# Cross-attention on eight cores: roundings and residual sums moved from ScalarE and GpSimd into GpSimd's transfers, context low parts to VectorE, one more bias addition to ScalarE

**Trace summary.** One profiled execution on the slowest core, in us unless ns is written; L12 is line 12 of the kernel. 1 busy time (PEld: TensorE's weight loads), 2 busy tenths in 40 slices (PEclk: granted clock), 3 DMA queues, 4 the chain that ended last, 5 costly groups with the idle time before them and its releaser, 6 DMA issues.

```text
span 136.6 us, 1538 instructions; the slowest of 8 cores (134.7 to 136.6 us)
## 1 busy us (share of the span) xinstructions
PE 128.4 (94%) x509; PEld 106.5 (78%) x509; DVE 94.6 (69%) x152; ACT 86.5 (63%) x179; POOL 47.7 (35%) x42
## 2 busy tenths in 40 slices
PE   7999999999999999999999799999999999999910
PEld 7988888888888887888887478888888988888900
DVE  0538974989999794797999969798322683224780
ACT  3668718999999691796922847691764603813640
POOL 2001000099000004503999980192094000773610
PEclk9998888888888888888888888888888888888885
DMA  4999999999108000000000296000003000021235
GB/s 119 180 293 298 318 349 343 296 260 260 62 7 300 0 0 5 0 0 0 0 0 0 29 106 254 0 0 0 0 6 148 0 0 5 0 84 70 77 131 102
DMA packets 6631, 14.00 MB, mean 103 GB/s; under 512 B 864, under 2 KB 1632, under 8 KB 6368
## 3 DMA queue, kind: packets, MB, share of 16 engines
q1 hardware_dynamic: 6480, 13.78, 34.8%
q10 hardware_dynamic: 144, 0.13, 0.3%
HBM read 11.81 MB, written 2.10 MB: 102 GB/s over the span
## 4 chain that ended last, share of the span: by engine, by line
PE 85%; DVE 9%; ACT 2%; issue 1%; DVEq 0%; POOL 0%; ACTq 0%; POOLq 0%
PE bank L254 30%; PE bank L280 14%; PE bank L420 12%; PE bank L299 9%; PE bank L346 7%; PE bank L428 3%; DVE q_squares L783 2%; DVE xT_lo L796 2%; DVE s_max L802 2%; PE bank L369 2%; PE bank L475 2%; DVE cT_in L789 1%; PE bank L400 1%; PE bank L404 1%; PE bank L319 1%; PE bank L329 1%
## 5 line engine op out<-in xcount | busy, mean ns | idle before, releaser
L1021 POOL PARTITION_ALL_REDUCE k_squares<-k_squares x2 | 6.5, 3244 | 34.6 <-DVE k_squares L783 34.6
L1026 POOL TENSOR_TENSOR c_lo<-c_in,c_hi 128x384 fp32r<-128x384 f32 x8 | 8.7, 1118 | 14.0 <-issue 7.1
L546 ACT ACTIVATE probs<-bank,s_bias 128x512 f32<-128x512 f32 x8 | 5.5, 686 | 11.4 <-DVE s_bias L804 11.3
L1042 POOL TENSOR_TENSOR y<-y,cT_in 128x512 f32<-128x512 f32 x4 | 5.1, 1282 | 18.5 <-ACT y L576 18.5
L740 DVE TENSOR_TENSOR cT_lo<-bank,cT_hi 128x512 fp32r<-128x512 f32 x6 | 4.1, 691 | 9.2 <-ACT cT_hi L483 9.2
L802 DVE TENSOR_REDUCE s_max<-bank 128x1 f32<-128x512 f32 x8 | 5.5, 687 | 5.7 <-PE bank L254 5.7
L420 PE MATMUL bank<-wv_hi,cT_hi 128*128 128x512 f32 x21 | 9.2, 438 | 0.0
L420 PE MATMUL bank<-wv_hi,cT_lo 128*128 128x512 f32 x21 | 9.1, 433 | 0.0
L420 PE MATMUL bank<-wv_lo,cT_hi 128*128 128x512 f32 x21 | 9.1, 433 | 0.0
L254 PE MATMUL bank<-pT_lo,c_hi 128*128 128x512 f32 x20 | 8.7, 433 | 0.0
L254 PE MATMUL bank<-pT_hi,c_hi 128*128 128x512 f32 x20 | 8.7, 433 | 0.0
(11 more groups left out here) (167 smaller groups left out, 381.9 us busy)
## 6 DMA issues: line engine op xcount, KB each, us to landing
c_in<-in_ctx_rows SPq DMA_DIRECT2D x2, 768.0 KB, 7.3
y<-in_w_out SPq DMA_DIRECT2D x4, 256.0 KB, 8.2
q_raw<-in_w_text SPq DMA_DIRECT2D x4, 256.0 KB, 9.6
xT_in<-in_x_cols SPq DMA_DIRECT2D x4, 256.0 KB, 9.6
probs<-in_x_cols SPq DMA_DIRECT2D x4, 256.0 KB, 10.7
y<-in_x_rows SPq DMA_DIRECT2D x1, 1024.0 KB, 9.6
xT_in<-in_x_rows SPq DMA_DIRECT2D x1, 1024.0 KB, 5.9
out_rows<-y SPq DMA_DIRECT2D x4, 256.0 KB, 2.5
```

The lines of the kernel that those rows point to most:

```text
L1021: nc.gpsimd.partition_all_reduce(audio.squares[:, 1, :], audio.squares[:, 0, :], P, bass.bass_isa.ReduceOp.add).then_inc(audio.summed, 1)
L1026: nc.gpsimd.tensor_tensor(lo, whole, f(hi), ALU.subtract).then_inc(made, 1)
```

**Old kernel.**

- time, median of 3 runs: 137.95 us (137.75 to 138.82)
- the profiled execution's own time: 138.85 us
- its span (slowest core, core 4): 136.6 us
- spans of the eight cores: 134.7 to 136.6 us
- granted TensorE clock, mean of a core: 0.817 to 0.824 of full speed
- busy: TensorE matmul: 128.4 us (94%)
- busy: VectorE: 94.6 us (69%)
- busy: ScalarE: 86.5 us (63%)
- busy: GpSimd: 47.7 us (35%)
- chain that ended last, by engine: PE 85%, DVE 9%, ACT 2%, issue 1%

**Task.**

```python
def layer_norm(x, gamma, beta):
    mu = jnp.mean(x, axis=-1, keepdims=True)
    var = jnp.mean(jnp.square(x - mu), axis=-1, keepdims=True)
    return (x - mu) * jax.lax.rsqrt(var + EPS) * gamma + beta

text_p = jnp.einsum('bld,dh->blh', H_l, W_text) + b_text      # H_l = x
audio_p = jnp.einsum('bsd,dh->bsh', H_a, W_audio) + b_audio   # H_a = ctx_768
Q = layer_norm(text_p, g1, beta1)
K = layer_norm(audio_p, g2, beta2)
V = audio_p
scores = jnp.einsum('blh,bsh->bls', Q, K) * scale             # scale = 1 / sqrt(512)
alpha = jax.nn.softmax(scores, axis=-1)
H_hyper = jnp.einsum('bls,bsh->blh', alpha, V)
H_hyper = jnp.einsum('blh,hk->blk', H_hyper, W_out) + b_out
return layer_norm(H_hyper + H_l, g_out, beta_out)
```

**Change tried.** Five things move, and the result that is computed stays the same.

- The high parts of the second text (`xT1_hi`) and of both contexts (`c_hi`) are no longer made by ScalarE from a loaded copy; GpSimd issues transfers from HBM whose destination is float32r, so that they arrive rounded. The second text's is one transfer of 1 MB with one semaphore instead of four chunks.
- The additions of `b_out` to `res_sum` and of `res_sum` to both residuals are accumulating transfers issued by GpSimd instead of GpSimd's tensor additions; `res_row` is gone.
- The low parts of the first context go from GpSimd to VectorE.
- The third bias addition (chunk 2) of both texts goes from VectorE to ScalarE.
- The order of VectorE's and ScalarE's lists changes between the `wv` product and the first batch's probabilities; the second audio's statistics lie in bank S[3] instead of R[2], so the wait for its norm moves from the fourth scores tile to the first transposes.

```diff
@@ -56,7 +56,7 @@
         wv_hi, wv_lo = sb("wv_hi", [P, KD, H], f32r), sb("wv_lo", [P, KD, H], f32r)
 
         res_parts = sb("res_parts", [P, H])
-        res_sum, res_row = sb("res_sum", [P, H]), sb("res_row", [P, H])
+        res_sum = sb("res_sum", [P, H])
 
         ident, ones = sb("ident", [P, P]), sb("ones", [P, P])
 
@@ -128,7 +128,7 @@
         s_cT1 = [sem(f"cT_of_batch1_landed{c}") for c in range(KD)]
         s_c_in = [sem(f"c_of_batch{b}_landed") for b in range(BATCHES)]
         s_x_in = [sem(f"x_of_batch{b}_landed") for b in range(BATCHES)]
-        s_b_row, s_rows, s_cols = sem("residual_row_landed"), sem("output_rows_landed"), sem("cols_landed")
+        s_rows, s_cols = sem("output_rows_landed"), sem("cols_landed")
 
         s_ones, s_const, s_ident0, s_ident = (
             sem("ones_made"), sem("constants_made"), sem("identity_cleared"), sem("identity_made"))
@@ -147,8 +147,8 @@
         s_xThi1, s_xTlo1, s_cThi1, s_cTlo1 = (
             sem("xT_hi_of_batch1_made"), sem("xT_lo_of_batch1_made"), sem("cT_hi_of_batch1_made"), sem("cT_lo_of_batch1_made"))
         s_cThi_first = sem("cT_hi_first_chunk_made")
-        s_chi, s_clo = sem("c_hi_made"), sem("c_lo_made")
-        s_xres = sem("x_plus_res")
+        s_chi, s_clo = [sem(f"c_hi_of_batch{b}_landed") for b in range(BATCHES)], sem("c_lo_made")
+        s_xres = [sem(f"x_plus_res_of_batch{b}") for b in range(BATCHES)]
 
         class Side:
 
@@ -169,7 +169,7 @@
         text = Side("text", xT_in, xT_hi, xT_lo, wt_hi, wt_lo, KH, q_raw_of, q_squares, qT_hi_of, qT_lo_of, 0, G1,
                     BETA1, (R, S), (R[3], R[3]))
         audio = Side("audio", cT_in, cT_hi, cT_lo, wa_hi, wa_lo, KD, k_raw_of, k_squares, kT_hi_of, kT_lo_of, 1, G2,
-                     BETA2, (S, R), (S[3], R[2]))
+                     BETA2, (S, R), (S[3], S[3]))
 
         s_smm, s_smax, s_sbias, s_exp, s_pinv = (
             sem("scores_product"), sem("scores_max"), sem("scores_bias"), sem("exp_made"), sem("p_inv_made"))
@@ -216,7 +216,6 @@
             sp.wait_ge(s_waTlo, KH)
             sp.dma_start(c_in[:, :, :], ctx_rows[0, :, :].rearrange("p (t d) -> p t d", t=T)).then_inc(s_c_in[0], DMA)
             sp.wait_ge(s_resparts, KH)
-            sp.dma_start(res_row[:, :], b_out.rearrange("(a h) -> a h", a=1).partition_broadcast(P)).then_inc(s_b_row, DMA)
             sp.dma_start(y0[:, :, :], x_rows[0, :, :].rearrange("p (t h) -> p t h", t=T)).then_inc(s_x_in[0], DMA)
             sp.wait_ge(s_xTlo, KH)
             sp.dma_start(y_of[1][:, :, :], x_rows[1, :, :].rearrange("p (t h) -> p t h", t=T)).then_inc(s_x_in[1], DMA)
@@ -313,7 +312,7 @@
                     return
 
                 for k in ks:
-                    pe.wait_ge(s_xThi1, k + 1)
+                    pe.wait_ge(s_xThi1, DMA)
                     hi_hi, hi_lo, lo_hi = of(k)
                     nc.tensor.matmul(S[c][:, :], *hi_hi, start=(k == 0), stop=False)
                     nc.tensor.matmul(S[c][:, :], *lo_hi, start=False, stop=False)
@@ -361,8 +360,6 @@
                     pe.wait_ge(s_pclo, done(0, KD, t))
                 elif b == 0 and t == 2:
                     pe.wait_ge(text.normed, KH)
-                elif b == 0 and t == 3:
-                    pe.wait_ge(audio.normed, 2 * KH)
                 passes(scores_bank[b][t][:, :], KH, s_smm, operands, range(KH), chunk if t == 0 else lambda k: None)
 
             def transpose_prob(t, j):
@@ -376,6 +373,8 @@
                 for j in range(T):
                     if t == 0:
                         pe.wait_ge(text.biased, done(1, KH, j))
+                    if t == 0 and j == 3:
+                        pe.wait_ge(audio.normed, 2 * KH)
                     transpose_prob(t, j)
 
             def transpose_probs1():
@@ -513,10 +512,6 @@
                 act.wait_ge(s_wo_in[k], DMA)
                 cut(wo_hi[:, k, :], wo_in[:, k, :], s_wohi)
 
-            def text1_hi(c):
-                act.wait_ge(s_xT1[c], DMA)
-                cut(xT1_hi[:, c, :], xT1_in[:, c, :], s_xThi1)
-
             def square(side, b, c):
                 act.wait_ge(side.biased, done(b, KH, c))
                 nc.scalar.activation(side.squares[:, c, :], side.raw[b][c], ACT.Square).then_inc(side.squared, 1)
@@ -525,6 +520,8 @@
 
                 sums = audio.squares[:, 1, :] if side is audio else text.stats[b][:, :]
                 act.wait_ge(side.summed, done(b, 1, 0))
+                if b and side is audio:
+                    act.wait_ge(text.biased, 2 * KH)
                 nc.scalar.activation(side.stats[b][:, :], sums, ACT.Ln, scale=1.0 / H,
                                      bias=consts[:, EPSILON, 0:1]).then_inc(side.log_made, 1)
                 act.wait_ge(side.log_made, done(b, 1, 0))
@@ -535,11 +532,6 @@
                 act.wait_ge(side.normed, done(b, KH, c))
                 nc.scalar.activation(side.hi[b][c], side.raw[b][c], ACT.Identity,
                                      bias=cols[:, side.beta, c:c + 1]).then_inc(side.hi_made, 1)
-
-            def context_hi(b):
-                act.wait_ge(s_c_in[b], DMA)
-                for t in range(T):
-                    cut(c_hi[:, t, :], c_in[:, t, :], s_chi)
 
             def exps(b, t):
                 act.wait_ge(s_sbias, done(b, T, t))
@@ -577,7 +569,7 @@
                                      bias=y_bias[:, t:t + 1]).then_inc(s_yn, 1)
 
             def residual_sum1(t):
-                act.wait_ge(s_xres, done(1, T, t))
+                act.wait_ge(s_xres[1], DMA)
                 nc.scalar.activation(y_squares[:, t, :], y_of[1][:, t, :], ACT.Copy,
                                      accum_out=y_sum[:, t:t + 1]).then_inc(s_ysum1, 1)
 
@@ -664,14 +656,12 @@
             normed_hi(audio, 0, 2)
             normed_hi(audio, 0, 3)
             for c in range(KH):
-                text1_hi(c)
-            for c in range(KH):
                 square(audio, 1, c)
             add_bias(text, 0, 0)
             add_bias(text, 0, 1)
+            add_bias(text, 0, 2)
             for c in range(KH):
                 square(text, 0, c)
-            context_hi(0)
             inverse_deviation(text, 0)
             normed_hi(text, 0, 0)
             normed_hi(text, 0, 1)
@@ -679,18 +669,20 @@
             add_bias(text, 1, 0)
             normed_hi(text, 0, 3)
             add_bias(text, 1, 1)
-            inverse_deviation(audio, 1)
+            add_bias(text, 1, 2)
             for c in range(KH):
                 square(text, 1, c)
-            for c in range(KD):
-                normed_hi(audio, 1, c)
             exps(0, 0)
+            inverse_deviation(audio, 1)
             exps(0, 1)
-            normed_hi(audio, 1, 3)
+            normed_hi(audio, 1, 0)
             exps(0, 2)
+            normed_hi(audio, 1, 1)
+            normed_hi(audio, 1, 2)
             exps(0, 3)
             for j in range(T):
                 probs_hi(0, j)
+            normed_hi(audio, 1, 3)
             inverse_deviation(text, 1)
             probs_ctx_hi(0, 0)
             normed_hi(text, 1, 0)
@@ -699,7 +691,6 @@
             normed_hi(text, 1, 2)
             normed_hi(text, 1, 3)
             probs_ctx_hi(0, 2)
-            context_hi(1)
             for t in range(T):
                 residual_sum1(t)
             minus_means1()
@@ -754,14 +745,19 @@
                 rest(waT_lo[:, k, :], waT_in[:, k, :], waT_hi[:, k, :], s_waThi, k + 1, s_waTlo)
                 rest(wo_lo[:, k, :], wo_in[:, k, :], wo_hi[:, k, :], s_wohi, k + 1, s_wolo)
 
+            def context_lo0(t):
+                dve.wait_ge(s_c_in[0], DMA)
+                rest(c_lo[:, t, :], c_in[:, t, :], c_hi[:, t, :], s_chi[0], DMA, s_clo)
+
             def rest_text1(c):
-                rest(xT1_lo[:, c, :], xT1_in[:, c, :], xT1_hi[:, c, :], s_xThi1, c + 1, s_xTlo1)
+                dve.wait_ge(s_xT1[c], DMA)
+                rest(xT1_lo[:, c, :], xT1_in[:, c, :], xT1_hi[:, c, :], s_xThi1, DMA, s_xTlo1)
 
             def add_bias(side, b, c):
 
                 dve.wait_ge(side.product_made, done(b, KH, c))
-                if c == 2:
-                    dve.wait_ge(side.biased, done(b, KH, 1))
+                if c == 2 or side is text:
+                    dve.wait_ge(side.biased, done(b, KH, c - 1))
                 if b and side is text:
                     dve.wait_ge(side.lo_made, c + 1)
                 nc.vector.tensor_scalar(side.raw[b][c], side.banks[b][c][:, :], bias_cols[:, side.bias, c:c + 1],
@@ -820,7 +816,7 @@
                 if t == 0:
                     dve.wait_ge(s_pinv, b + 1)
                     if b == 0:
-                        dve.wait_ge(s_xres, T)
+                        dve.wait_ge(s_xres[0], DMA)
                     else:
                         dve.wait_ge(s_xcent, T)
                 dve.wait_ge(s_omm, done(b, T, t))
@@ -922,38 +918,45 @@
                 norm(audio, 0, c)
             first_text_lo(3)
             normed_lo(audio, 0, 0)
-            normed_lo(audio, 0, 1)
```

(86 more changed lines are left out.)

**Forecast.** TensorE was taken to bound the kernel; 137.95 us less the 0.4 us wait for the last exponential gave 137.5 us, within 136.8 to 139.2 us, with 0.74 for within 1%.

**Effect.** The edit saved 0.81% of the run time.

The changed kernel takes 137.37 us (median of 20 runs, 136.97 to 138.24) beside 138.53 us (137.75 to 139.4) for the kernel before in 20 runs. The ratio is 0.9919, with a 95% interval of 0.9897 to 0.9941: some 0.8% faster, 1.16 us between the medians.

What follows compares the result with a forecast made beforehand.

Steps and rivals of the forecast that it cites:

- That only TensorE's waits could move the end: Second batch's text projection to the end: TensorE's own work is untouched, so only its two 0.4 us waits, or new ones, count.
- the wait for the last exponential: TensorE's wait for batch 0's last exponential, 0.4 us, hanging on VectorE's late scaled maximum; claimed to go.
- That VectorE was late because GpSimd's tensor additions ran beside it: Two square additions at 67.78 us took 3.21 us beside GpSimd's residual additions; they should fall to 1.38 us, 1.8 us less.
- That 0.4 us was all that TensorE could use: At batch 0's last exponential: of about 0.8 us earlier readiness, TensorE can use 0.4 us.
- the second wait: Hand-over from the fourth transpose to ScalarE: TensorE's 0.4 us wait for the first rounded transposed probability stays.
- That the last exponential would come 0.8 us earlier: ScalarE's last exponential, begun at 75.19 us before: about 0.8 us earlier, despite VectorE's added low parts and later audio work.
- That the rounding transfer would land in time: Rounded second text, issued about 34.1 us, wanted at 46.54 us; even twice a plain transfer's 5.9 us would do.
- The way to a slower time: Rounding transfer shares its queue, lands 2 to 3 us after 46.54 us; about 140.5 us; slower by over 1% given 0.14.

**Why the prediction was right on the sign and the range, and too small.**

The forecast was 137.5 us, or 0.4 us less than the 137.95 us of before, most likely within 1%. Measured were 137.37 us and a gain of 1.16 us (ratio 0.9919), inside the range and within 1%, but nearly three times the forecast gain. That 137.37 us lies so near 137.5 us is luck: over 20 runs the kernel before took 138.53 us, 0.58 us more than the 137.95 us that the sum started from, and the larger gain made up for it.

- **That only TensorE's waits could move the end:** this step failed. About half of the gain of the profiled spans (0.75 of 1.34 us) lies behind TensorE's last matmul, though a part of that half is slow landings of stores that no run ties to the change. ScalarE's issue of the last store took 1.00 to 1.36 us in all eight cores before and takes 0.37 us after, because ScalarE's list is eight instructions shorter (182 in the trace instead of 190) and an instruction fetch no longer falls just ahead of it. Eight tiny copies added to ScalarE's list in the changed kernel brought the slow issue back in 16 cores of 16 (1.03 to 2.04 us); the same copies in the kernel before removed it in 16 of 16 (0.37 us). The sum had no term for it. Before the change its row stood in the trace: an issue of 1.21 us beside SyncE's 0.33 us for a store of the same size.
- **That the wait for the last exponential would go, for 0.4 us:** right. It was 0.4 us in the profiled core and is gone, and TensorE's path up to the last transposes became 0.44 us shorter.
- **That VectorE was late because GpSimd's tensor additions ran beside it:** right, and shown. With the residual sum alone turned into transfers and VectorE's order left as it was, the two square additions took 1.49 us instead of 3.21 us and TensorE's path from the second text's first matmul to its last group was 80.21 us, in the two cores at a granted clock of 0.82, the same as with the whole change (80.19 to 80.21 us; 80.75 to 81.35 us before). The Trainium skill ("SBUF — State Buffer", "SBUF: two separate sides") says of the ports shared by VectorE and GpSimd that a VectorE operation with two SBUF inputs and a GpSimd operation that reads SBUF exclude each other. By that rule the trace agrees: additions of two SBUF tiles grew from 0.69 to about 1.6 us, while norms that read a PSUM bank kept 0.74 us (three in 2.06 us) beside GpSimd's work. The new order brings one more such overlap: GpSimd's second all-reduce now runs from 62.93 to 66.17 us, and the VectorE addition beside it takes 2.31 us instead of 0.69 us (2.30 or 2.31 us in all eight cores):

```profile
63.41 2.31 DVE L779 TENSOR_TENSOR q_squares<-q_squares 128x512 f32<-128x512 f32 x1
```

- **That 0.4 us was all that TensorE could use:** the term was mis-sized. The gain of this path was 0.87 us in the profiled cores and 0.77 us in the mean of eight. Beside the 0.44 us, 0.22 us came in the last transpose, which stood behind the same wait, and 0.21 us in the products with the low parts of the probabilities: VectorE began those at 77.72 us, late from the same contention, and now begins at 76.25 us. The wait list did not name that delay, since it was 0.2 us; it showed in the chain as four matmuls in 1.26 us where 1.05 us is their usual time.
- **That the second wait would stay:** right, 0.4 us both times.
- **That the last exponential would come 0.8 us earlier:** near. It went from 75.19 to 74.36 us in the profiled cores; counted from TensorE's first use of the second text it was 0.6 us in the mean of the eight cores. With the residual transfers alone, and none of VectorE's new work, it was 1.2 us earlier, with no gain in TensorE's path from the further 0.6 us.
- **That the rounding transfer would land in time:** right. Issued at 34.29 us in the profiled core, it landed 7.3 us later (5.4 to 7.9 us over the eight cores), against a deadline of 46.4 us. The 5.9 us that it was compared with was the faster of two plain transfers of 1 MB in the trace of before; the other took 9.6 us. The way to a slower time, a late landing, did not happen at this clock.

The main cause of the measured 1.16 us is that GpSimd's tensor additions no longer run beside VectorE and delay it: 0.77 us of TensorE's path. A second, smaller one is that a shorter ScalarE list moves an instruction fetch away from the last store. Its issue is 0.6 us and more shorter, but of that only 0.2 to 0.5 us reach the end. In cores where all other stores landed in their usual time, the end took 8.35 us before and 8.12 us after (4 and 8 cores), 8.06 us before and 7.81 us with the copies added to the kernel before, at a full clock (4 and 8 cores), and 8.13 us changed and 8.62 us changed with the copies (8 cores each, mixed clocks). The rest of the 0.75 us at the end comes from four cores of the profile of before whose other stores landed late as well. That is not shown to come from the change: with the fast issue, too, 6 of 40 cores had such landings (2.9 us or more for one of SyncE's last two stores), and 16 of 48 with the slow one. Against the gains the start was 0.18 us later in the profiled run, which is less than the start differs from core to core (1.0 us).

How much of the whole time each is worth is less sure than that both exist. At a clock of 0.82, and in sessions of their own, the changed kernel was 0.8 us ahead of the kernel before and the changed kernel with the copies 0.6 us, which gives the issue some 0.2 us. But the residual transfers alone were only 0.2 us ahead in whole spans (134.75 against 134.95 us), less than their 0.77 us of path, and the kernel before with the copies, and so with the fast issue, was not faster (135.6 us both, 12 and 30 cores). At a full clock its ratio was 1.003 to 1.005, where TensorE was 1.7% slower (19.04 to 19.37 us for the same 84 matmuls) with the copies and their tile in place, which made the test unfit. The other parts of the change (high parts and context low parts moved, third bias addition, new order) show no gain of their own in TensorE's path at 0.82: it has 80.21 us without them. Whether they gain elsewhere stays open.

The Trainium skill ("Runtime: NRT & Kernel Launch", "Instruction fetch mechanics") says that the cost of crossing into a new block of instructions is "mostly hidden". In the middle of the lists no wait in these traces contradicts that; just ahead of the last store the issue takes 0.6 us and more longer, and 0.2 to 0.5 us of it are not hidden.

**What to carry to other kernels.**

Count what GpSimd's tensor operations do to VectorE's additions over the whole stretch in which they overlap, and follow each late VectorE result to its own reader: the first wait that goes is not the only one. Read the end of the kernel as its own stage, down to how long the issue of the last store takes; if it is far above the 0.33 to 0.37 us seen here and an instruction fetch stands ahead of it, a few instructions more or less earlier in that engine's list can move it. Look at the landings of the other stores before you credit the whole end to it, and compare spans only within one session. When instructions are added as a probe, give them no new tile ahead of others, or place it last: here 32 bytes per partition went with 1.7% of TensorE's pace at a full clock.

**What the runs showed of the hardware.**

- An instruction fetch shortly ahead of ScalarE's transfer issue goes with a slow issue. Of the 88 cores in all profiles of this study, 48 had an issue of 0.98 to 2.04 us and 40 one of 0.37 us; a fetch stood in the 1.5 us ahead of it in 46 of the 48 (in the other two it came within 0.1 us after the issue began) and in none of the 40. The number of instructions in ScalarE's list decided which: 190 in the three kernels with the slow issue, 182 or 198 in the three with the fast one. SyncE's issue of the store 0.4 us earlier was slowed too, to as much as 1.45 us instead of 0.33 us, in 27 of the 48 and in none of the 40.
- GpSimd's first tensor operation behind a partition all-reduce began 6.8 to 7.7 us after it, over seven profiles (at 63.59 us behind an all-reduce that ended at 56.45 us, in the profile of before), with nothing shown that it waited for.
- VectorE's additions of two SBUF tiles took 0.69 us alone and 1.6 us beside GpSimd's tensor additions; beside the traffic of GpSimd's transfers its two context low parts were not slower (1.02 us at 52.27 us after, with the residual transfers in flight, and 1.03 us at 66.43 us with none).
- The change is worth something else at another clock. With the residual transfers alone, cores at a full clock (0.974 and more) went from 124.4 to 122.4 us, while cores at 0.82 went from 134.95 to 134.75 us in one session; TensorE's path shrank by 2.2 us and by 0.8 us. At a clock of 0.92 and more the new place of the audio statistics (bank S[3]) also costs something: TensorE waits 1.8 us for the norm of the second audio's last chunk, and at 0.82 it doesn't wait.
